# Moving the experts' gate-times-up product from VectorE to ScalarE and GpSimd during the memory search

### What does this kernel compute?

```python
def entmax15(x):        # three times, over 256 memory slots, 8 heads
    x = (x - jnp.max(x, -1, keepdims=True)) / 2.0
    ...                 # finds tau_star, exact by a sort
    return jnp.square(jnp.clip(x - tau_star, 0.0, None))
...
for _ in range(NUM_STEPS):                       # 3
    scores = jnp.einsum('bhsd,hnd->bhsn', xi, K) * beta
    w = entmax15(scores)
    xi = jnp.einsum('bhsn,hnd->bhsd', w, V)
...
g = jnp.einsum('td,eid->eti', t, eg_w)           # 16 experts, 176 wide
u = jnp.einsum('td,eid->eti', t, eu_w)
hh = jax.nn.silu(g) * u
routed = jnp.einsum('eti,edi,te->td', hh, ed_w, cw)
shared = jax.nn.silu(t @ sg_w.T) * (t @ su_w.T) @ sd_w.T
out = x + (routed + shared).reshape(b, s, d)
```

### What was edited?

In the memory search beside experts, ScalarE copies the up part from PSUM to the tile `hidden` right after silu, and GpSimd multiplies `hidden` by the (weighted) gate part in place, right after it has applied the routing weights. VectorE's multiplications there go away. TensorE waits for the copy, in place of the product, before it writes the up part's bank again. The experts that run alone are as before.

```diff
@@ gate_up (TensorE)
-            if self.lag == 1 and which == 1:
-                pe.wait_ge(m.hidden_ready, b * CH + (n + 2))
+            if self.lag == 1 and n > 0 and which == 1:
+                pe.wait_ge(m.up_saved, b * CH + n)
@@ silu (ScalarE)
         act.wait_ge(m.gu_done, b * CH + (n + 1))
+        if self.lag == 1:
+            act.wait_ge(m.hidden_ready, b * CH + (n + 1))
         act.activation(self.act_g[:, n % 2, :], self.ps[self.banks[n % 2][0]][:, :], ACT.Silu).then_inc(m.silu_done, 1)
+        if self.lag == 1:
+            act.activation(self.hidden[:, n % 2, :], self.ps[self.banks[n % 2][1]][:, :], ACT.Copy).then_inc(m.up_saved, 1)
@@ new (GpSimd)
+    def hide_beside(self, pool, n):
+        m, b = self.m, self.b
+        if n >= OWN:
+            pool.wait_ge(m.weighted_ready, b * (CH - OWN) + (n - OWN + 1))
+        pool.wait_ge(m.up_saved, b * CH + (n + 1))
+        pool.nop(nofuse=True)
+        pool.tensor_tensor(self.hidden[:, n % 2, :], self.hidden[:, n % 2, :], self.act_g[:, n % 2, :], ALU.mult).then_inc(m.hidden_ready, 1)
@@ chunk (GpSimd)
                 if beside and OWN <= n < CH:
                     experts.weigh(pool, n)
+                if beside and 0 <= n < CH:
+                    experts.hide_beside(pool, n)
@@ chunk (VectorE), and its calls at 12 places of the turns and after them
-            def chunk(n):
-                if beside and 0 <= n < CH:
-                    experts.hide(dve, n)
...
-                        chunk(at)
...
```

More of the change, by code:

```diff
@@ L366, in shared @@
     m.gu_done, m.silu_done, m.weighted_ready, m.hidden_ready = sem("gu_done"), sem("silu_done"), sem("weighted_ready"), sem("hidden_ready")
+    m.up_saved = sem("up_saved")
     m.down_done, m.result_ready, m.out_stored = sem("down_done"), sem("result_ready"), sem("out_stored")
@@ L1372, in _ @@
                         sums(2, 0)
-                        chunk(at + 1)
                         router.keep_transposed(dve)
@@ L1378, in _ @@
                         coming_maxima(coming, other, 5)
-                        chunk(at + 2)
                         sums(3, 0)
@@ L1383, in _ @@
                         coming_maxima(coming, other, 7)
-                        chunk(at + 3)
                         update(pair, 3)
@@ L1438, in _ @@
             finals(PAIRS[1][1], STEPS - 1)
-            chunk(LAST)
             output(0)
```

### Where does the old version spend its time?

How to read it: one execution, slowest core, us unless ns; L and a number is a source line. 1 busy time by engine, 2 the same in 40 slices (tenths; PEclk the granted TensorE clock), 3 DMA queues, 4 the chain that set the end, 5 groups by cost and what they waited for, 6 DMA issues and landing times. The chain is left out here.

```text
span 2083.3 us, 31489 instructions
## 1 busy us (share of the span) xinstructions
PE 1831.8 (88%) x8522; PEld 1495.0 (72%) x8522; DVE 1373.3 (66%) x4175; ACT 1032.5 (50%) x2461; POOL 620.2 (30%) x1048
## 2 busy tenths in 40 slices
PE   7664478999899898998999987999899998999898
PEld 6553366778777786777777776777677776777787
DVE  5999984443999974443899994443699995454311
ACT  2665544552566553552567652554366753455111
POOL 0666631221344331220234430221133441122022
PEclk9887689999999999999999998999999999999899
DMA  4344523311223203210222223220133221320164
GB/s 144 133 151 151 186 92 132 102 41 49 80 89 103 93 29 132 94 59 26 84 92 89 89 64 121 72 82 11 61 105 107 89 82 51 123 81 31 63 220 155
DMA packets 87145, 195.71 MB, mean 94 GB/s; under 512 B 10352, under 2 KB 37744, under 8 KB 86960
## 3 DMA queue, kind: packets, MB, share of 16 engines
q1 hardware_dynamic: 84272, 191.47, 27.5%
q10 hardware_dynamic: 2688, 2.11, 0.3%
HBM read 165.62 MB, written 27.92 MB: 93 GB/s over the span
## 5 line engine op out<-in xcount | busy, mean ns | idle before, releaser
L547 PE MATMUL bank<-tT_hi,wgu 128*128 128x512 f32 x800 | 290.5, 423 | 19.7 <-ACT act_g L565 10.4
L1239 DVE BATCH_NORM_STATS2 bn_True<-r_True 128x6 f32<-128x512 f32 x432 | 268.9, 692 | 3.2 <-ACT r_True L1086 3.2
L854 POOL TENSOR_SCALAR r_True<-R_True,tau_True 128x256 f32<-128x256 f32 x432 | 198.0, 478 | 181.3 <-DVE tau_True L1266 181.3
L1086 ACT ACTIVATE r_True<-R_True,neg_tau_True 128x256 f32<-128x256 f32 x432 | 179.4, 498 | 90.2 <-DVE tau_True L1266 90.2
L530 POOL TENSOR_TENSOR act_g<-act_g,cwB 128x512 f32<-128x512 f32 x88 | 112.3, 1276 | 342.8 <-ACT act_g L565 342.8
L1528 POOL TENSOR_SCALAR prob_rest<-prob_rest,rinv_rest 128x128 f32<-128x128 f32 x192 | 100.2, 541 | 369.3 <-DVE rinv_rest L1723 369.3
L909 PE MATMUL bank<-fold_G,wT_True 128*128 128x256 f32 x768 | 176.1, 382 | 26.5 <-ACT R_True L1075 17.0
L547 PEld LDWEIGHTS bank<-tT_hi,wgu 128*128 128x128 f32 x800 | 153.1, 191 | 59.6 <-DVE hidden L573 13.2
L1075 ACT ACTIVATE R_True<-bank,one_less_max_True 128x256 f32<-128x256 f32 x288 | 112.1, 472 | 161.9 <-DVE one_less_max_True L1219 161.9
L557 PE MATMUL bank<-wd,hidden 128*128 128x256 f32 x800 | 190.2, 381 | 1.2 <-DVE hidden L573 1.2
L909 PEld LDWEIGHTS bank<-fold_G,wT_True 128*128 128x128 f32 x768 | 143.0, 190 | 52.5 <-ACT R_True L1075 22.2
(11 more groups left out here) (277 smaller groups left out, 3870.0 us busy)
## 6 DMA issues: line engine op xcount, KB each, us to landing
wgu<-halves SPq DMA_DIRECT2D x100, 512.0 KB, 3.4
halves<-parts SPq DMA_DIRECT2D x49, 512.0 KB, 2.9
first_w<-halves SPq DMA_DIRECT2D x32, 512.0 KB, 3.2
wd<-in_wd SPq DMA_DIRECT2D x100, 128.0 KB, 3.4
whole<-in_units SPq DMA_DIRECT2D x49, 256.0 KB, 3.4
wv_rest<-halves SPq DMA_DIRECT2D x12, 1024.0 KB, 5.8
w_odd_rest<-halves SPq DMA_DIRECT2D x24, 512.0 KB, 3.6
cwB<-cw_dram SPq DMA_DIRECT2D x32, 256.0 KB, 3.8
```

Of the source, the lines that this page charges most:

```text
L547: last = pe.matmul(self.ps[bank[which]][:, :], self.wgu[:, n % BUFS, w, which, c, :], t[:, c, :], start=(i == 0), stop=(i == len(terms) - 1))
L854: last = pool.tensor_scalar(r[:, i, j, e, :], R[:, pair[i], j, e, :], BIG, tau[:, i, 2 * j + e:2 * j + e + 1], ALU.min, ALU.max)
L1086: last = act.activation(r[:, i, j, e, :], R[:, pair[i], j, e, :], ACT.Relu, bias=neg_tau[:, pair[i], 2 * j + e:2 * j + e + 1])
L1239: dve.bn_stats(bn[:, k % 2, i, j, :], r[:, i, j, :, :].rearrange("p e n -> p n e")).then_inc(m.stats_done, 1)
```

### How fast was the old version?

| what | value |
|---|---|
| time, median of three runs | 2086.21 us |
| profiled execution, its time | 2085.12 us |
| profiled execution, its span | 2083.3 us |
| TensorE matmul busy, whole span | 1831.8 us (88%) |
| VectorE busy, whole span | 1373.3 us (66%) |
| ScalarE busy, whole span | 1032.5 us (50%) |
| GpSimd busy, whole span | 620.2 us (30%) |
| 595 to 745 us (inside one memory search beside experts): TensorE, VectorE, ScalarE, GpSimd busy | 92%, 94%, 63%, 41% |
| granted TensorE clock, mean | 0.952 |

### Did it help?

Slower: a run takes 1.8% more time than it did.

The kernel after takes 2122.9 us (median of four runs) against 2084.8 us for the kernel before on the same chips: ratio 1.0175, 95% interval 1.0148 to 1.0203. The change makes the kernel 38 us slower: 12.7 us if it is shared out over the three memory searches that have experts beside them. The profiled execution has a span of 2117.1 us.

A forecast was written before the change was run, and what follows sets the result against it. In the searches beside experts the prediction took VectorE's chain as the bound, with TensorE close behind. From 2086 us, 51 saved, 49 added for held updates and 7 for copies gave 2091 us, range 2058 to 2118.

The forecast's parts named there:

- Removed from VectorE: In three searches beside experts: 25 VectorE products of 0.682 us each leave, 17.1 us per search, 51 us, nearly all gain.
- The term for ScalarE: 25 copies of about 0.6 us per search make TensorE's four score waits each perhaps 0.6 us later: 7 us over three.
- The holding of VectorE: GpSimd's new product lands on VectorE's update, holding it 0.9 us, 18 times per search: 49 us over three.
- The strongest way to the other side: Products fall more often beside VectorE's long statistics instructions, unheld; two thirds of 51 us stay: about 2055 us.

### Why was the prediction right and wrong?

**The cause of the measured outcome.** In the middle of the memory search TensorE sets the pace, in round trips with ScalarE, and VectorE is close behind it. Taking work from VectorE therefore gave little; the copies on ScalarE made those round trips longer, and GpSimd's product held VectorE's update, so that the next tau, and with it ScalarE's work for TensorE, came later. From the kernel before at 2084.8 us: with the up copy and GpSimd's product both cut to 16 columns the kernel took 2071.0 us (13.8 us gained); with the copy whole again 2095.5 us (24.5 us lost); with the product whole again, which is the kernel after, 2122.9 us (27.4 us lost). The sum is 38 us slower. In the profiled executions the three searches alone took, in the same order, 828.7, 824.5, 845.0 and 875.4 us: 4 us gained, 20 and 30 us lost. The 47 us that they grew are more than the 38 us of the kernel, because the three stretches of causal attention behind them took 11.1 us less (615.0 to 603.9 us), with the same matmuls at a granted clock of 0.98 in place of 0.95 to 0.96.

**The direction was right, the size was not.** The prediction said 2091 us, slower by 5 us, range 2058 to 2118; measured were 2122.9 us. Its sum was -51 for VectorE's products, +49 for VectorE's update held by GpSimd, +7 for the copies. Measured on the same steps: -14, +27, +24. Two of these misses, 37 us for VectorE's products and 17 us for the copies, went one way, and the third, 22 us for the held update, went the other and hid part of them.

**The step that failed: "Removed from VectorE ... nearly all gain, as TensorE still has about 8% idle".** VectorE was busy 94% of the time from 595 to 745 us and TensorE 92%. The prediction called the chain there VectorE's, and took TensorE's idle 8% for room. It isn't room. In the rows of the kernel before, 17.9 of the 21.8 us of TensorE's idle time in the first search end on ScalarE (3.5 us for silu, 5.7 us for R, 3.2 and 5.5 us for the saved weights): round trips in which TensorE fills a bank, ScalarE empties it and TensorE goes on. A shorter VectorE leaves them as they are. With VectorE's products alone cut to 16 columns, about 12 us less VectorE work per search, the kernel took 2082.5 us, ratio 0.9994 (0.9982 to 1.0007), and TensorE's idle time was 22.2 us against 21.8. VectorE waited in its place: 8.9 us for scores against 2.6. Over three turns in the middle of the first search, from one group of transposes to the like group, TensorE took 120.26 us in both kernels. The 13.8 us that the change gains when its additions are cut small are more than that run gave, and most of them are not in the searches: in the profiled executions the searches were 4.2 us shorter in all, as with VectorE's products alone cut (3.5 us), and the causal attention behind them 11.2 us, at the higher granted clock.

**The term for ScalarE was mis-sized.** The prediction gave the copies 7 us, by four waits of TensorE for scores. The copies cost 24.5 us within the change, and 25.9 us (ratio 1.0124, 1.0104 to 1.0143) as one extra copy per chunk added alone to the kernel before. The mechanism was right, but it works at more places than the four: TensorE's transposes waited 1.67 us after the change, and 1.22 us with the extra copy alone, where they had waited 0.34 us, because the copy stands ahead of the saving of the weights on ScalarE. Of the idle time ahead of the transposes, 5.5 us on the saved weights became 14.3 us. Scores of the first step, which had waited 0.1 us, now waited 4.9 us.

**The holding of VectorE was right, in place and in length, but not in what it costs.** The prediction said that the new product would land on the update and hold it by up to 1.0 us, 16 us per search. The small instructions of VectorE took 17.9 us more per search (63.4 to 81.3 us), as at 622.89 us, where one over 16 columns took 1.21 us in place of 0.18. In the traces of the first search 23 of them took over 0.8 us, where 6 had before: 17 more, and the prediction said 18. Added alone to the kernel before, such a product cost 44 us (ratio 1.0203, 1.0179 to 1.0226), close to the 49 us of the prediction. In the kernel after it cost 27.4 us; ScalarE's waits for the next tau in the first search rose from 23.9 us with the product over 16 columns to 40.3 us with it whole. The likely reasons for the smaller price are that part of it falls into VectorE's new idle time and that TensorE no longer waits for a product of VectorE; neither was run by itself. With the product replaced by three one-tensor instructions of 0.40 us each, 1.19 us of GpSimd in place of 1.27 us, the kernel took 17.4 us less: behind such an instruction one of VectorE's took 0.43 us.

The Trainium skill's page SBUF — State Buffer, in its section Who interferes with whom, says that VectorE's instructions with two SBUF inputs contend with a GpSimd instruction that reads SBUF, and that the lock is held for a whole instruction. By that rule the trace agrees: 1.21 us behind one instruction of 1.27 us, 0.43 us behind one of 0.40 us. The same skill's page Perfetto Trace Analysis, section Optimizing Scalar/DVE Operations, warns that moving work between GpSimd and VectorE might not help because they share a read port; the runs here agree and give it a price, 27.4 us for 75 products.

**The strongest way to the other side** in the prediction, a faster kernel at 2055 us, would have needed two thirds of the 51 us to remain. Even with both additions cut to 16 columns the kernel took 2071.0 us.

**What stays open.** Whether GpSimd's two-tensor form holds VectorE longer than a one-tensor instruction of the same length was not separated; and how the product's 27.4 us divides between the held update and sweeps that begin later was only bounded (17.4 us against 10.0 us) by the run with short instructions. Why the granted clock in the causal attention was 0.98 in the kernel after and 0.95 to 0.96 before stays open too; without it the loss would have been some 11 us larger.

### What carries over to other kernels?

When two engines are both over 90% busy, ask which one's idle time is made of round trips that the change doesn't shorten: work taken from the other may come back as its waiting, as it did here, while work added to the other can still cost its full length (14.0 us more in VectorE's update, 14.7 us more per search). Only a run that takes the work away and adds nothing tells. Before work moves to an engine with room, look at what stands right behind it in that engine's order and who waits for that; here 0.6 us in front of a bank's release cost a third of a microsecond of the kernel each time, on an engine 63% busy. A product on GpSimd beside a VectorE chain of small dependent instructions cost single instructions of that chain nearly its own length (1.21 us beside one of 1.27 us), and less when it was replaced by short instructions.

### What did the runs show of the hardware that was not expected?

- Not only VectorE's instructions with two inputs are held. With one more GpSimd product per chunk, VectorE's tau (one tensor times a constant, 16 columns) took 1215 ns once in 72 times, at 736.22 us beside a product that began at 736.11 us, where it takes 174 ns. In the kernel before the like took 1122 ns in the first memory search, the one without experts, as at 87.09 us beside a GpSimd product of 1.28 us that began at 86.90 us. The reciprocals of the update stayed at 244 to 253 ns on the mean. From the run with one more product:

```profile
L1273 DVE TENSOR_SCALAR tau_True<-neg_tau_True x72: 174/174/1215, 532.9 to 1775.1; 128x16 f32<-128x16 f32 x72
```

  (durations: least, median, greatest.) The long sums over 512 columns stayed at 690 to 696 ns on the mean in every kernel.
- GpSimd's product over 16 columns took 0.22 us and over 512 columns 1.27 us. Its tensor_scalar with two constants took 0.40 us over 256 columns, with a constant and a value per partition 0.48 us.
